# Convolution rounds alternate with light rounds of a shared PSUM bank, x_dbl runs on two column tiles, and ScalarE visits its side work twice a pair

### Which function is being tuned?

```python
# layer 0, per sample
rw = softmax(relu(pool @ r_w1.T + r_b1) @ r_w2.T + r_b2)
out = silu(bn1(einsum('oc,bchw->bohw', exp_w, x)))                # 96 -> 576 channels
out = silu(bn2(dwconv5x5(out, einsum('be,eckl->bckl', rw, dw_w))))
out = out * sigmoid(silu(mean(out) @ se_w1.T + se_b1) @ se_w2.T + se_b2)
x = x + bn3(einsum('boc,bchw->bohw', einsum('be,eoc->boc', rw, pw_w), out))
# layer 1, on the group-normed x
xx, z = split(x @ W_in + b_in)                                    # 192 channels each
xc = silu(dwconv3x3(xx) + b_dw)
xl = concat([flat, flat, flipped, flipped])                       # 768 channels, L = 784
x_dbl = xl @ W_x                                                  # 768 -> 6 + 16 + 16
delta = softplus(x_dbl[..., :6] @ W_delta + b_delta)
h = exp(delta * A) * h + delta * u * B                            # scan over L, 16 states per channel
y = sum_n(h * C) + D * u
out = (layer_norm(y1 + y2 + y3 + y4) * silu(z)) @ W_out
# layers 2 and 3: FFT mixer, fp8 MLP, linear attention, fp8 MLP (the "tail")
```

### What does the change do?

The places of the lead change. The fifteen rounds after the convolutions stand three slots later; two more steps of `delta` (2 and 3) move from the end of the trip to slots 3 and 6 of the next; 5x5 convolution rounds stand in every other slot but for one adjacent pair; the mixing of the experts moves ahead of and behind `dbl`. `dbl` is one round that fills rows 0 to 37 and 64 to 101 of the bank, read by one activation and stored by two DMAs. ScalarE has an extra visit between the even and the odd decay, and reads the first half of a `delta` step there.

```diff
-NEAR = 4
+NEAR = 2
-CONVS = (("expand", 0), ("expand", 1), ("expand", 2), ("expand", 3), ("conv", 0, 0), ("conv", 0, 1), ("expand", 4), ("conv", 1, 0), ("conv", 1, 1),
-         ("expand", 5), ("conv", 2, 0), ("conv", 2, 1), ("expand", 6), ("expand", 7), ("conv", 3, 0), ("conv", 3, 1), ("expand", 8),
+CONVS = (("expand", 0), ("expand", 1), ("expand", 2), ("conv", 0, 0), ("conv", 0, 1), ("expand", 3), ("conv", 1, 0), ("expand", 4), ("conv", 1, 1),
+         ("expand", 5), ("conv", 2, 0), ("expand", 6), ("conv", 2, 1), ("conv", 3, 0), ("expand", 7), ("conv", 3, 1), ("expand", 8),
          ("conv", 4, 0), ("conv", 4, 1), ("conv", 5, 0), ("conv", 5, 1))
-CONV_SLOTS = (1, 2, 3, 4, 5, 6, 7, 8, 9, 11, 12, 13, 15, 16, 17, 18, 19, 20, 21, 22, 23)
+CONV_SLOTS = (1, 2, 4, 5, 7, 8, 9, 10, 11, 12, 13, 14, 15, 17, 18, 19, 20, 21, 23, 24, 26)
-HEAD["hidden",], HEAD["gate",], HEAD["group",] = slot(24), slot(25), slot(29)
-HEAD["point", 0], HEAD["point", 1] = slot(27), slot(27) + SECOND
-for s, (a, b) in enumerate(((31, 34), (32, 35), (33, 37))):
+HEAD["hidden",], HEAD["gate",], HEAD["group",], HEAD["dbl",] = slot(27), slot(28), slot(32), slot(41)
+HEAD["point", 0], HEAD["point", 1] = slot(30), slot(30) + SECOND
+for s, (a, b) in enumerate(((34, 37), (35, 38), (36, 39))):
     HEAD["proj", s], HEAD["conv3", s] = slot(a), slot(b)
 for h in range(2):
-    HEAD["dbl", h] = slot(39) + SECOND * h
     for m in range(NEAR):
-        HEAD["delta", m, h] = slot(41 + m) + SECOND * h
-    HEAD["mix", h] = slot(45 + h)
-FAR = {("delta", m, h): slot(k) + SECOND * h for m, k in ((4, 10), (5, 14)) for h in range(2)}
+        HEAD["delta", m, h] = slot(43 + m) + SECOND * h
+    HEAD["mix", h] = slot(40 + 2 * h)
+FAR = {("delta", m, h): slot(k) + SECOND * h for m, k in ((2, 3), (3, 6), (4, 16), (5, 22)) for h in range(2)}
-KERNEL_AT = ((3, 5), (7, 9), (15, 17), (21, 23), (29, 31), (37, 39))
+KERNEL_AT = ((3, 5), (7, 9), (17, 19), (25, 27), (33, 35), (41, 43))
...
-                for h in range(2):
-                    yield AT["dbl", h]
-                    pe.wait_ge(bank_read.sem, bank(span, "dbl", h) - 1)
-                    pe.wait_ge(xc_in.sem, xc_in.at(i))
-                    for m in range(NK):
-                        last = mm(P[0:DR + 2 * NS, 0:HALF], wx[:, m, :], half(u_of(m), h), start=m == 0, stop=m == NK - 1)
-                    last.then_inc(bank_filled.sem, 1)
+                yield AT["dbl",]
+                pe.wait_ge(bank_read.sem, bank(span, "dbl") - 1)
+                pe.wait_ge(xc_in.sem, xc_in.at(i))
+                for m in range(NK):
+                    for h in range(2):
+                        last = mm(P[64 * h:64 * h + DR + 2 * NS, 0:HALF], wx[:, m, :], half(u_of(m), h), start=m == 0, stop=m == NK - 1)
+                last.then_inc(bank_filled.sem, 1)
...
-                        mm(P[:, 0:HALF], wdl[:, m, :], half(dbl[0:DR, :], h)).then_inc(bank_filled.sem, 1)
+                        mm(P[:, 0:HALF], wdl[64 * h:64 * h + DR, m, :], dbl[64 * h:64 * h + DR, :]).then_inc(bank_filled.sem, 1)
...
                 for m in range(first, end):
                     for h in range(2):
-                        yield AT["delta", m, 0] + READ
+                        yield AT["delta", m, 0] + (1.4, 1.8)[h]
...
                 for j in range(0, NU, 2):
                     decaying(j, DP[:, 0:L], 2, even_r)
+                    go_on(between, j - 1.5)
                     odd(j + 1)
                     go_on(between, j - 1)
```

More of the change, by code:

```diff
@@ L226, in build @@
         wx = sb("wx", [128, NK, DR + 2 * NS])
-        wdl = sb("wdl", [DR, NK, 128])
+        wdl = sb("wdl", [64 + DR, NK, 128])
         bdl = sb("bdl", [128, NK])
@@ L264, in build @@
         pww = packed[:, 0:E * T0 * C].rearrange("p (e n) -> p e n", e=E)
-        xn1, share, dbl = (dwo[0:rows, m:m + 2, :].rearrange("p m l -> p (m l)") for m, rows in ((6, C), (8, 128), (10, DR + 2 * NS)))
+        xn1, share = (dwo[0:rows, m:m + 2, :].rearrange("p m l -> p (m l)") for m, rows in ((6, C), (8, 128)))
+        dbl = dwo[0:64 + DR + 2 * NS, 10, :]
         dww = dwo[0:KP, 6:8, :].rearrange("p m l -> p (m l)")[:, 0:E * TAPS].rearrange("p (e n) -> p e n", e=E)
@@ L326, in build @@
         g_in, g_rs, g_pw, g_sh, xn1_r = sig("group_stats"), sig("group_rstd"), sig("group_power"), sig("group_shift"), sig("xn1_ready")
-        xc_in, bc_st = sig("conv_out_copied", 32 * S3), sig("bc_stored", 16)
+        xc_in, bc_st = sig("conv_out_copied", 32 * S3), sig("bc_stored", 32)
         dl_e, dl_l, dl_r, du_r = sig("delta_exp", NK), sig("delta_log", NK), sig("delta_ready", NK), sig("du_ready", NK)
@@ L366, in build @@
                           (rb1, "rb1"), (seb1, "seb1"), (seb2, "seb2"), (bn1, "bn1"), (bn2, "bn2"), (bn3, "bn3"), (win, "win"), (winz, "winz"),
-                          (b_in, "b_in"), (b_z, "b_z"), (wt3, "wt3"), (b3, "b3"), (alog, "alog"), (wx, "wx"), (wdl, "wdl"), (bdl, "bdl"),
+                          (b_in, "b_in"), (b_z, "b_z"), (wt3, "wt3"), (b3, "b3"), (alog, "alog"), (wx, "wx"), (bdl, "bdl"),
                           (dpr, "dpr"), (ln_g, "ln_g"), (ln_b, "ln_b"), (wout, "wout"), (w2T, "w2T"), (bn5, "bn5"),
@@ L370, in build @@
             param(dst.ap() if hasattr(dst, "ap") and callable(dst.ap) else dst, A[name])
+        for h in range(2):
+            param(wdl[64 * h:64 * h + DR, :, :], A["wdl"])
         param(bff[C:C + 1, :], A["bff"])
@@ L879, in lead, with ahead @@
                 yield from pre(i, span)
-                yield from mix(i + 1, span)
+            def ahead(i, span):
+                return Beside(lead(i, span)), Beside(mix(i + 1, span))
             go_on([Beside(mix(0, (FIRST, 0), True))], END)
-            go_on([Beside(lead(0, (FIRST, 0)))], END)
-            scan(0, Beside(steps(0, (LOOP, 0), NEAR, NK)), Beside(lead(1, (LOOP, 0))))
+            go_on(list(ahead(0, (FIRST, 0))), END)
+            scan(0, Beside(steps(0, (LOOP, 0), NEAR, NK)), *ahead(1, (LOOP, 0)))
             with pe.Fori(1, NB - 1) as i:
-                scan(i, Beside(tail(i - 1)), Beside(steps(i, (LOOP, i), NEAR, NK)), Beside(lead(i + 1, (LOOP, i))))
+                scan(i, Beside(tail(i - 1)), Beside(steps(i, (LOOP, i), NEAR, NK)), *ahead(i + 1, (LOOP, i)))
             scan(NB - 1, Beside(tail(NB - 2)), Beside(steps(NB - 1, (LAST, NB - 1), NEAR, NK)))
@@ L985, in pre @@
             def pre(i, span):
-                yield AT["group",] + 2.4
+                yield AT["group",] + 1.9
                 act.wait_ge(g_sh.sem, g_sh.at(i))
@@ L1009, in pre @@
                         act.dma_start(xc[s][other, cols], xc[s][rows, cols]).then_inc(xc_in.sem, 16)
+                yield AT["dbl",] + READ
+                act.wait_ge(bank_filled.sem, bank(span, "dbl"))
+                ac(dbl, P[0:64 + DR + 2 * NS, 0:HALF], ACT.Copy).then_inc(bank_read.sem, 1)
+                act.wait_ge(bank_read.sem, bank(span, "dbl"))
                 for h in range(2):
[L1011 to L1015, removed]
+                    act.dma_start(sample_of(bc_dram[:, 1:, h * HALF:(h + 1) * HALF], i), dbl[64 * h + DR:64 * h + DR + 2 * NS, :]).then_inc(bc_st.sem, 16)
             def positive(i, span, first, end):
@@ L1020, in positive @@
                     for h in range(2):
-                        yield AT["delta", m, 0] + READ
+                        yield AT["delta", m, 0] + (1.4, 1.8)[h]
                         if h == 0 and m == 0 and later(i):
-                            act.wait_ge(drive_r.sem, drive_r.at(i - 1, 4 * NS))
+                            act.wait_ge(drive_r.sem, drive_r.at(i - 1, 2 * GROUP))
                         elif h == 0 and m == NEAR and later(i):
@@ L1063, in kept @@
                 for s in range(2):
-                    yield 2 * GROUP * (s + 1) + 1.5
+                    yield 2 * GROUP * (s + 1) + 0.5
                     if later(i):
@@ L1070, in post @@
             def post(i):
-                yield 1.5
+                yield 0.5
                 act.wait_ge(summed.sem, summed.at(i))
@@ L1193, in _ @@
             go_on([Beside(mixed((FIRST, 0), True))], END)
-            go_on(list(ahead(0, (FIRST, 0))), END)
-            go_on([Beside(stacks(1, (FIRST, 0)))], END)
+            go_on([*ahead(0, (FIRST, 0)), Beside(stacks(1, (FIRST, 0)))], END)
             scan(0, *far(0, (LOOP, 0)), *ahead(1, (LOOP, 0)), Beside(stacks(2, (LOOP, 0))))
@@ L1502, in _ @@
             go_on([Beside(shares(0))], END)
-            go_on([Beside(lead(0, (FIRST, 0)))], END)
-            go_on([Beside(shares(1))], END)
+            go_on([Beside(lead(0, (FIRST, 0))), Beside(shares(1))], END)
             scan(0, Beside(steps(0, NEAR, NK)), Beside(lead(1, (LOOP, 0))), Beside(shares(2)))
```

### What did one profiled run look like?

The page is one execution under the profiler, slowest core; times in us unless marked ns, Lnnn a source line. Parts: engine busy times, 40 slices in busy tenths (PEclk is TensorE's granted clock), DMA queues, the critical chain, the costliest instruction groups (busy, mean ns, idle before and its releaser), DMA issues. The chain is left out here.

```text
span 24195.0 us, 334323 instructions
## 1 busy us (share of the span) xinstructions
PE 19257.7 (80%) x100834; PEld 7102.7 (29%) x100834; DVE 19300.5 (80%) x17938; ACT 15668.8 (65%) x21156; POOL 6355.0 (26%) x3909
## 2 busy tenths in 40 slices
PE   5878888788788887887888878878788788787887
PEld 1223322232232232322322323223223232232232
DVE  4887888888878878888888788888887887888877
ACT  3666666666666666666666666666666666666664
POOL 1222222222222222222222222222222222222222
PEclk8888888888888888888888888888888888888887
DMA  5445545444445454454544544445445444454452
GB/s 145 127 126 130 130 124 131 130 128 128 126 130 130 124 131 131 128 128 126 132 128 125 130 132 128 128 127 131 127 125 130 132 127 129 126 132 127 125 131 73
DMA packets 1415304, 3083.50 MB, mean 127 GB/s; under 512 B 206782, under 2 KB 781570, under 8 KB 1404775
## 3 DMA queue, kind: packets, MB, share of 16 engines
q1 hardware_dynamic: 1372134, 2992.83, 47.0%
q10 hardware_dynamic: 40960, 64.26, 1.0%
HBM read 2796.23 MB, written 221.51 MB: 125 GB/s over the span
## 5 line engine op out<-in xcount | busy, mean ns | idle before, releaser
L1552 POOL TENSOR_TENSOR drive<-du,Bb 128x784 f32<-128x784 f32 x3072 | 5685.9, 1851 | 16533.0 <-DVE drive L1215 16525.9
L584 PE MATMUL state_sum<-state,fold 128*64 128x392 f32 x24576 | 5639.1, 587 | 897.7 <-DVE state L1359 891.3
L1215 DVE TENSOR_TENSOR prod<-state_sum,Cb 128x784 f32<-128x784 f32 x3072 | 2960.5, 964 | 3331.3 <-PE state_sum L584 3325.8
L1359 DVE TENSOR_TENSOR_SCAN state<-decay_even,drive 128x784 f32<-128x784 f32 x3072 | 5500.3, 1790 | 122.0 <-ACT decay_even L914 9.8
L1359 DVE TENSOR_TENSOR_SCAN state<-decay,drive 128x784 f32<-128x784 f32 x3072 | 5505.8, 1792 | 15.1 <-POOL drive L1552 15.1
L914 ACT ACTIVATE decay_even<-delta,alog 128x784 f32<-128x784 f32 x3072 | 2817.3, 917 | 4045.4 <-DVE state L1359 3977.6
L584 PE MATMUL scan_sum<-prod,fold 128*64 128x392 f32 x12288 | 3023.5, 567 | 1697.0 <-DVE prod L1215 1696.5
L584 PE MATMUL bank<-rep,taps 120*32 120x392 f32 x30720 | 3166.9, 534 | 83.6 <-DMA rep<-expanded_images 33.8
L1215 DVE TENSOR_TENSOR drive<-du,Bb 128x784 f32<-128x784 f32 x3072 | 2938.3, 956 | 124.9 <-issue 88.2
L584 PEld LDWEIGHTS state_sum<-state,fold 128*64 128x64 f32 x24576 | 1713.3, 153 | 4204.7 <-issue 2512.9
L914 ACT ACTIVATE decay<-delta,alog 128x784 f32<-128x784 f32 x3072 | 2871.8, 935 | 4.8
(11 more groups left out here) (169 smaller groups left out, 18477.5 us busy)
## 6 DMA issues: line engine op xcount, KB each, us to landing
Bb<-bc_rows SPq DMA_DIRECT2D x3072, 392.0 KB, 4.2
rep<-expanded_images SPq DMA_DIRECT2D x3840, 168.0 KB
Cb<-bc_rows SPq DMA_DIRECT2D x3072, 196.0 KB, 3.5
expanded_images<-image SPq DMA_DIRECT2D x1152, 112.0 KB, 2.8
rep<-conv_in_images SPq DMA_DIRECT2D x1152, 112.0 KB, 3.2
dwo<-in_pww SPq DMA_DIRECT2D x65, 1152.0 KB, 5.7
conv_in_images<-image SPq DMA_DIRECT2D x384, 112.0 KB, 2.7
xc<-xc ACTq DMA_DIRECT2D x384, 98.0 KB, 2.6
```

Source lines behind the costliest of these rows:

```text
L584: return pe.matmul(out, lhsT, rhs, start=start, stop=stop)
L1215: return v.tensor_tensor(out, a, b, op)
L1359: v.tensor_tensor_scan(state[:, j % STATES, :], DP[:, 0:L] if j % 2 == 0 else decay[:, j // 2 % DECAYS, :], drive[:, j % 2, :], 0.0, ALU.m ...
L1552: pool.tensor_tensor(drive[:, j % 2, :], du[:, 2 * s + r, :], Bb[:, b % BSLOTS, :], ALU.mult).then_inc(drive_r.sem, 1)
```

### What were the times without the change?

| | |
|---|---|
| time, median of 3 | 24197.85 us (24195.92 to 24202.42) |
| profiled execution | 24196.8 us, span 24195.0 us |
| busy | DVE 19300.5 us (80%), PE 19257.7 (80%), ACT 15668.8 (65%), POOL 6355.0 (26%) |
| one trip of the sample loop, between two reads of the mixed taps | 373.8 us |
| idle of DVE until `state_sum`, 10335 to 10480 us | 20.2 us in 11 waits, the longest 5.0 us |
| the same, 10480 to 10570 us | 15.3 us in 7 waits, the longest 6.2 us; until `bank` 4.2 us |
| the same, 10570 to 10710 us | 17.3 us in 7 waits, the longest 6.3 us |

### What happened to the run time?

Change in run time: -3.0%.

The changed kernel takes 23436.18 us (median of 4 runs, 23404.57 to 23574.18) against 24198.89 us before. The ratio is 0.9696, 95% interval [0.9655, 0.9736]: 762.7 us less, or 12.1 us of each of 63 trips. The profiled execution was the longest of the four, 23574.18 us (span 23572.4), so its rows show some 140 us less of the gain than the median does.

A forecast was written before the change was run, and what follows sets the result against it. VectorE was taken to bound the kernel while waiting for TensorE's fold; terms of about 10 us a trip, less 2 us, gave 8 us times 63 trips, about 500 us, so 23700 us, between 23380 and 24080 us.

The forecast's parts named there:

- VectorE waits for the fold of the states, and TensorE is late: VectorE bounds but waits 3326 of 24195 us for the fold, about 52 us a trip, because TensorE runs in order.
- Alternation of the convolution rounds: On TensorE, convolution rounds directly behind another fall from seven to one: six times near 0.8 us, about 4 to 5 us.
- new meetings: 2 us a trip taken off for three 3x3 rounds now adjacent, tail work meeting rounds, and ScalarE side work before the odd decay.
- x_dbl on two column tiles: TensorE's x_dbl matmuls overlap, 8.3 us in one pair becoming about 4.2, and a bank read goes: about 3.5 us a trip.
- The extra visit of ScalarE: Delta reads one decay earlier cut TensorE's waits by up to 0.9 us in each of six; 2 to 3 us counted.
- The feared loss on ScalarE: Side work between decays forces table loads and delays bank reads; 2 us a trip more than won gives about 24320 us.

### Why was the prediction right, and which steps of it missed?

The forecast was 23700 us with a range of 23380 to 24080; the kernel took 23436 us. Direction and bound were right; the gain was 762 us instead of 500, and the sum reached its size with some terms too high and others absent, which is in part luck.

**The main cause.** ScalarE, which has time to spare, did its side work late, and two engines that run in order stood for it: TensorE, whose fold VectorE then waited for, and VectorE itself. Doing it earlier is 2.7% of the 3.0 to 3.4% gained. Going from the kernel before, in ratios: x_dbl in one round alone 0.9934 [0.9915, 0.9952]; with ScalarE's copies out of `scan_sum`, its normalisation of the input and the first read of each delta step earlier 0.9788 [0.9768, 0.9808]; with ScalarE's extra visit 0.9662 [0.9646, 0.9678]; with the new places, the whole change, 0.9696 [0.9655, 0.9736]. The earlier reads, 1.5%, free TensorE: they made the mean trip (over trips 3 to 59 of a profiled execution, as all means here) 6.4 us shorter, and VectorE's wait for the fold fell by 5.2 us of it (51.4 to 46.2). The extra visit, 1.3%, frees VectorE directly: of 5.1 us a trip, 4.8 are its wait for ScalarE's activations for the tail (9.4 to 4.7) and 0.8 its wait for the fold, while other waits grew a little.

**VectorE waits for the fold of the states, and TensorE is late.** Right. VectorE's busy time hardly moved (19301 to 19255 us); its wait for the fold fell from 3326 to 2956 us in the profiled execution. In the mean trip of that execution all its idle time fell from 71.5 to 62.7 us, of which the wait for the fold is 5.6 us. What the forecast left out is that VectorE also waited 9.3 us a trip for ScalarE, and that the extra visit would act there.

**Alternation of the convolution rounds, 4 to 5 us a trip, less 2 us for new meetings.** This is the step that failed. With all places put back as before, and the rest of the change kept, the kernel took 23401.71 us: the places as a whole are worth nothing that these runs can tell. The forecast priced a round by its neighbours of its own kind and left 2 us for all new meetings. With the new slots kept and only the order of before put into them, the kernel took 23955.48 us, 8.2 us a trip more than the change, because a convolution round then met the tail's inverse transform and VectorE waited 4.9 us for one fold instead of 1.6. So the order of rounds matters by as much as twice what was forecast, and the old order in the old slots already avoided these meetings: the two pairs that cost most take 7.9 and 9.5 us there, against 12.1 and 12.2 with the old order in the new slots. In the profiled executions the new places won 3.8 us a trip in pairs 33 to 47 (105.8 us with the old places, 102.0 with the new) and lost 6.4 in pairs 4 to 32 (230.7 against 237.1). Pairs 7 to 26, with most of the convolution rounds, got 2.2 us shorter, but pairs 4 to 6, where delta steps moved in beside the first rounds, 5.0 us longer, and pairs 27 to 32 3.6 us longer. Some 2 us of the net loss are only that the profiled execution of the changed kernel was a long one. What the alternation is worth by itself no run shows.

**x_dbl on two column tiles, 3.5 us a trip.** The mechanism was right: the pair with the round fell by 4.1 us, and its matmuls took 4.1 us instead of 8.3. The size was not: alone it gave 0.66%, 2.5 us a trip, and taken out of the changed kernel it cost 92 us, 1.5 a trip, which is not clear of the noise. Some of it was given back later in the trip: two pairs on, TensorE's granted clock was 0.50 instead of 0.74, and the pair behind that took 8.16 us instead of 5.25. The page "TensorEngine Tiling (Array Packing)" of the Trainium skill, section "Key Properties", says that different tiles can load weights and multiply in parallel; the halved time agrees.

**The extra visit of ScalarE, 2 to 3 us a trip.** The size was near, the mechanism was not. The visit gave 3.8 us in the new places (23674.0 us without it; the intervals leave 2 to 3 us possible) and about 4.8 us in the old ones. The forecast counted TensorE's wait inside delta steps. The visit does shorten that wait, from 8.8 to 5.2 us a trip in the old places, but VectorE's wait for the fold fell by only 0.8 us with it. What it took is VectorE's own wait for ScalarE's activations for the tail, which the sum put at nothing: 4.8 us in the old places (9.4 to 4.7) and 4.1 in the new (11.9 to 7.8). That this term came out near is luck. The split is read from the waits in the traces; no run moved only the tail's activations.

**Not in the sum: reads that stand earlier in ScalarE's own order.** The copies of `scan_sum` alone gave 24101.59 us (ratio 0.9932), 2.6 us a trip; TensorE had waited 485 us for two of the three, all told, a wait that the forecast had not looked up. The first half of the delta read ahead of tail work, with no extra visit, gave 24147.49 us (0.9947), 2.0 us a trip. The product of the three parts run alone is 0.9934 x 0.9932 x 0.9947 = 0.9814; the rest to 0.9788 is the earlier read of the normed input, which had no run of its own, or one part helping another.

**The feared loss on ScalarE.** The table loads did rise, from 3349 to 3473, which at 1.283 us each is 159 us of ScalarE. The page "ScalarE: Activation LUTs" of the Trainium skill, section "What ACT_TABLE_LOAD costs", has the same 1283 ns. But ScalarE is busy for only 67% of the span, and the visit still paid, so that side of the forecast did not come about.

### What carries over to other kernels?

Where an in-order engine feeds the bottleneck, list what ends each of its waits, and of the bottleneck's own, before pricing its work: a late read by a third engine can cost as much as a round of matmuls (5.05 us before one copy here, 4.1 us for a convolution round) and is moved by one number. In an interleaved schedule, a round is priced by everything that shares its slot, the other stream's work too, and a new layout of places is best tried against the old one with all other parts kept. A part that saves 4 us in its own pair may be worth half of that at the end of the trip.

### What did the runs show that was not expected?

- Less or earlier work for TensorE can slow it soon after. With x_dbl in one round, and as well with the copies of `scan_sum` earlier, the granted clock in pair 42 was 0.50 instead of 0.74 and the next pair took 8.2 and 8.0 us instead of 5.25, though TensorE had the same instructions to do in these pairs as before. In the changed kernel the delta steps stand elsewhere, and pair 43 takes 5.25 us again, while pair 44, with a delta step, stands at 0.50.
- The reordering inside one visit of ScalarE (the first read of each delta step ahead of tail work), with the same instructions on the same engine, was worth 0.53%.
- By the waits in the traces, the extra visit's gain is almost all in what VectorE waited for ScalarE, although TensorE's waits for ScalarE's delta reads fell by 3.7 us a trip as well.
- The changed kernel spreads more from run to run than the kernel before, 23404.57 to 23574.18 us against 24195.92 to 24202.42, at clocks of 0.880 to 0.881. Why it does was not looked into.
